# First attention's projections placed between the last token job's steps; constants, bias rows, routing and weight loads of a fused kernel rearranged

## The chip, the cores and the metric

The kernel runs on one core of a Trainium2 chip. The metric is the device time of one execution in microseconds (us). The core's engines each run a list of instructions of their own and wait for each other through semaphores: TensorE (PE) multiplies and transposes into PSUM, VectorE (DVE) and ScalarE (ACT) read PSUM and SBUF, GpSimd (POOL) reads SBUF alone, and SyncE (SP) issues most of the DMA transfers. POOL issues the indirect ones.

## What is computed

Images (4, 32, 128, 128) become 256 tokens each by an 8x8 patch convolution, then go through two layers of linear attention and a feed-forward part (`tok`), and with 32 text tokens form h of (4, 288, 192). Four blocks follow, each added to h:

```
h = h + attn(layernorm(h))      # talking heads: 12x12 mixes before and after the softmax, reaction term
h = h + ffn(layernorm(h))       # attention of 12 heads, then 8 experts, the best 2 for each token
h = h + attn1(layernorm(h))     # one head, normalised over a whole image
h = h + ffn1(layernorm(h))      # 8 experts, the best 1 for each token
```

The experts' part of a token: `top_k` of its 8 logits, and the sum over the chosen experts e of `weight * (act(t @ w1[e] + b1[e]) @ w2[e] + b2[e])`. All is float32.

## The kernel before

Everything is one program, written engine by engine; what an engine does stands in the order in which its function says it, and the order across engines is set by semaphores alone. Tiles of 96 rows are used from h on (12 of them, three for each image b; NT = 3, TT = 12, B = 4), tiles of 128 rows before it.

**Token stage.** JOBS = 8 jobs (2 layers x 4 images) run as a pipeline by `step`: at step s the engines work on job s (`now`), s-1 (`last`), s-2 (`second`), s-3 (`third`) and s-4 (`fourth`). `fourth` holds the last normalisation and the head for an image of the second layer: PE turns the tokens (`turn_tokens`, L477) and multiplies by the head's weights (`token_heads`, L575), DVE adds the bias row into h (L1449), takes statistics, and writes the normalised rows to z (`ln_apply_at`, L1372). POOL computes each reciprocal root (`power`, L1971). There are 12 steps, 0 to 11. In step 11 only `fourth` of image 3 is left.

**First attention's projections.** PE waits for `fused_consts` (POOL's constants) and `ld_fused` (loads). Then for each image it turns z (`turn_first`, L641) and computes queries and keys (L653) and values (L660) in `qkv96(5, ...)`. ACT keeps turned tokens and queries (L1166, L1176), DVE keys and values (L1509, L1512). Ahead of these copies DVE has a block of constants (L1527 to L1535). POOL, once the last image's tokens are turned, clears the padding of `vpad` (L1993), writes a row of ones into `kT` (L1995), fills `ones`, `pt`, `rs` and `iota8` (L1997 to L2001), releases `fused_consts`, adds the projection's bias row to all of h in one instruction (L2005), and then makes the mixed queries (L2014) that the loop of scores (L688) reads.

**Second attention.** A loop over NU = 112 row blocks u: POOL masks queries (L2046), PE computes scores and turns them (L771, L781), DVE and ACT keep them in `PT[i % 3]`, PE multiplies by the values (L797). Ahead of the loop POOL adds a bias row to all of z in one instruction (L2035).

**Mixture of experts**, `mixture(s)` for s = 0 (2 choices, 26 slots of 128 rows) and s = 1 (1 choice, 16 slots). SP loads the first weights of all experts into `w1all` (L2153; over the space of `PT`), stores the tokens (L2179) and loads second weights (L2159), in this order. DVE's `route(s)` finds for each token its slot: PE counts with a triangular matrix (L870, L871), DVE copies the counts (L1679), sums them over tiles by repeated doubling (L1686, L1687), finds each expert's slots (L1692 to L1698) and each slot's expert (L1702 to L1705), each token's place (L1707 to L1724), and writes one-hot matrices (L1726 to L1731). PE multiplies these (L881), and DVE writes row numbers to `slot_row` (L1744). POOL then gathers rows by them (L2062; it waits also for the stored tokens), PE turns them (L893, L894), and the loop over pairs of slots starts (L903). DVE copies the chosen expert's weights to `w1s` (L1752). While PE waits it runs products that nobody reads, `idle_products(n)` (L435): 5 ahead of L881, and after it 8 for s = 0 and 3 for s = 1.

## Time and profile before

| | us |
|---|---|
| median of 3 runs (977.39 to 982.63) | 979.68 |
| the profiled execution | 979.99 |
| its span, first to last instruction | 978.1 |
| PE busy | 915.4 (94%) |
| DVE busy | 526.3 (54%) |
| ACT busy | 437.1 (45%) |
| POOL busy | 258.0 (26%) |

The profile's page gives sums for the whole span. The sections that matter here were read from the trace: its timeline (the instructions of an engine in order of time, with the idle time ahead of each and what ended it), its chain of waits (followed back from the last instruction), and its windows (busy time of each engine and TensorE's granted clock in a stretch, 1.00 for 2.4 GHz and 0.50 for 1.2 GHz). A time like "at 186.47" counts from the span's start. Matmuls are pipelined, so the start of the next row says more about a group than its own length.

### The profile page before, as it was taken

The numbers are of one execution on the slowest core, as the hardware profiler recorded it, in microseconds if no ns is written. First come the engines' busy times: TensorE is split into PE (matmuls) and PEld (weight loads), VectorE is DVE, ScalarE is ACT, GpSimd is POOL, SyncE is SP. The second block draws the span as 40 slices with busy tenths as digits, with TensorE's granted clock in tenths as the row PEclk, the third lists the DMA queues.
The fourth block names the chain that finished last, engine by engine and source line by source line (L and its number), as shares of the span: only waits on it lengthen the run. The fifth ranks groups of instructions, "written<-read, shape, count | busy, mean of one in ns | idle before, by whom it ended". The sixth has DMA issues, their size and how long they took to land.

```text
span 978.1 us, 21132 instructions
## 1 busy us (share of the span) xinstructions
PE 915.4 (94%) x7346; PEld 731.3 (75%) x7347; DVE 526.3 (54%) x1682; ACT 437.1 (45%) x1158; POOL 258.0 (26%) x392
## 2 busy tenths in 40 slices
PE   7999998599999999998999999878999998988996
PEld 3588887378888888887676666665999975876995
DVE  0588888734445446452556666585344346455333
ACT  0366774135544545442246666421445524322452
POOL 1100001413322323220323333112454411003431
PEclk9999999699999999998999999968999989979998
DMA  9900000200000000000000000086111149042113
GB/s 320 318 11 1 2 1 1 98 0 2 2 2 2 2 2 2 2 2 3 1 1 1 1 1 1 1 167 214 48 44 42 43 98 185 1 167 97 44 36 89
DMA packets 31068, 50.27 MB, mean 51 GB/s; under 512 B 4540, under 2 KB 21868, under 8 KB 30988
## 3 DMA queue, kind: packets, MB, share of 16 engines
q1 hardware_dynamic: 26764, 40.55, 14.5%
q0 software_dynamic: 4224, 8.66, 2.7%
q8 instruction: 50, 0.82, 0.3%
q14 instruction: 30, 0.25, 0.1%
HBM read 41.13 MB, written 8.06 MB: 50 GB/s over the span
## 4 chain that ended last, share of the span: by engine, by line
PE 86%; DVE 8%; ACT 2%; issue 1%; DMA 1%; POOL 1%; SPq 0%; ACTq 0%; DVEq 0%; POOLq 0%
PE bank L688 12%; PE bank L940 9%; PE bank L697 7%; PE bank L771 6%; PE bank L903 6%; PE bank L706 4%; PE bank L781 4%; PE bank L653 3%; PE bank L913 3%; PE bank L797 2%; PE bank L435 2%; PE bank L660 2%; PE bank L547 1%; PE bank L443 1%; PE bank L556 1%
## 5 line engine op out<-in xcount | busy, mean ns | idle before, releaser
L688 PE MATMUL bank<-low,qg 96*120 96x288 f32 x464 | 133.4, 410 | 0.5 <-DVE low L1512 0.5
L1549 DVE TENSOR_REDUCE nm<-bank 120x1 f32<-120x288 f32 x116 | 53.0, 457 | 109.7 <-PE bank L688 108.2
L2014 POOL TENSOR_TENSOR qg<-low,wlT 96x240 f32<-96x240 f32 x116 | 68.8, 595 | 163.2 <-PE bank L688 143.8
L1190 ACT ACTIVATE pt<-bank,nm 120x288 f32<-120x288 f32 x116 | 58.0, 500 | 108.5 <-DVE nm L1549 108.1
L1971 POOL TENSOR_TENSOR rstd<-ve,mhalf 96x3 f32<-96x3 f32 (+1 forms) x44 | 34.9, 793 | 261.4 <-DVE ve L1362 261.4
L697 PEld LDWEIGHTS bank<-wms,pt 121*96 121x96 f32 x696 | 84.9, 162 | 16.6 <-issue 0.6
L697 PE MATMUL bank<-wms,pt 121*96 121x120 f32 x696 | 90.0, 265 | 0.4 <-ACT big L1201 0.4
L688 PEld LDWEIGHTS bank<-low,qg 96*120 96x120 f32 x464 | 76.7, 183 | 18.0 <-issue 2.1
L940 PE MATMUL bank<-low,big 128*128 x504 | 87.7, 329 | 0.8 <-ACT big L1276 0.7
L940 PEld LDWEIGHTS bank<-low,big 128*128 128x128 f32 x504 | 81.6, 189 | 4.2 <-issue 4.2
L771 PE MATMUL bank<-low,qg 96*126 96x288 f32 x224 | 75.8, 421 | 0.9 <-DVE low L1512 0.9
L1259 ACT ACTIVATE yT<-bank,nm 126x288 f32<-126x288 f32 x112 | 55.6, 499 | 46.2 <-DVE nm L1638 46.1
L2062 POOL DMA_INDIRECT big<-tokens,slot_row x42 | 46.2, 1100 | 113.8 <-PE bank L894 61.5
L1276 ACT ACT_TABLE_LOAD x21 | 26.9, 1283 | 105.7 <-PE bank L913 105.7
L1638 DVE TENSOR_REDUCE nm<-bank 126x1 f32<-126x288 f32 x112 | 50.4, 453 | 40.1 <-PE bank L771 40.0
L1752 DVE COPY low<-big 128x1152 f32 x42 | 31.9, 762 | 67.3 <-PE bank L903 64.1
L2046 POOL TENSOR_TENSOR qg<-low,hmask 96x126 f32<-96x126 f32 x112 | 43.9, 393 | 91.5 <-PE bank L771 91.3
L1276 ACT ACTIVATE big<-bank,low 128x128 f32<-128x128 f32 x252 | 67.2, 398 | 0.3
L903 PE MATMUL bank<-big,low 128*128 128x128 f32 x504 | 65.4, 279 | 0.6 <-DVE big L1766 0.6
L903 PEld LDWEIGHTS bank<-big,low 128*128 128x128 f32 x504 | 60.4, 191 | 3.5 <-DVE big L1766 0.8
L781 PEld LDWEIGHTS bank<-ident,yT 126*96 126x96 f32 x336 | 39.5, 126 | 21.4 <-ACT yT L1259 3.7
L781 PE MATMUL bank<-ident,yT 126*96 126x126 f32 x336 | 54.1, 269 | 0.4 <-ACT yT L1259 0.3
(251 smaller groups left out, 1702.9 us busy)
## 6 DMA issues: line engine op xcount, KB each, us to landing
low<-in_ew SPq DMA_DIRECT2D x16, 579.0 KB, 7.6
big<-in_ew SPq DMA_DIRECT2D x4, 1152.0 KB, 14.3
big<-in_patches SPq DMA_DIRECT2D x4, 1024.0 KB, 13.6
big<-in_patches SPq DMA_DIRECT2D x7, 512.0 KB, 8.0
big<-in_ew SPq DMA_DIRECT2D x4, 768.0 KB, 20.4
tokens<-y SPq DMA_DIRECT2D x3, 864.0 KB, 18.6
z<-results SPq DMA_DIRECT2D x8, 216.0 KB, 4.0
low<-in_qkv_w SPq DMA_DIRECT2D x2, 768.0 KB, 10.9
```

Source lines behind the costliest of these rows:

```text
L688: mm = pe.matmul(bank[v % 3][0:MR, 0:N], qg[v % 4][0:r, k, :], kT[0:r, k, N * b:N * b + N], start=(k == 0), stop=(k == CK - 1))
L697: mm = pe.matmul(bank[3 + v % 2][0:CP, MR * c:MR * c + MR], pt[v % 4][:, CP * c:CP * c + CP], wms[v % 4][:, :], start=True, stop=True)
L771: pe.matmul(bank[u % 3][0:HC * n, 0:N], qb[u % 4][:, 0:HC * n], kT[0:CP, o, N * b:N * b + N], start=True, stop=True).then_inc(mh_s, 1)
L781: mm = pe.transpose(bank[3 + u % 3][0:CP, HC * n * c:HC * n * (c + 1)], P_rows[u % 4][0:HC * n, CP * c:CP * c + CP], ident[0:HC * n, 0:HC ...
L903: mm = pe.matmul(half[p][q][:, f, :], w1s[p][:, 128 * (HH * q + f):128 * (HH * q + f) + 128], xsT[p][:, 1 - q, :], start=(first and f == 0 ...
L940: mm = pe.matmul(bank[6 + p][:, 0:C], hidS[p][:, f, :], w2all[:, bass.ds(e, 1), C * f:C * f + C], start=(f == 0), stop=(f == FC - 1))
L1190: act.activation(pt[v % 4][0:MR, :], bank[v % 3][0:MR, 0:N], ACT.Exp, bias=nm[v % 4][0:MR, :], accum_out=sums[v % 4][0:MR, :]).then_inc(tk ...
L1259: act.activation(P_rows[u % 4][0:HC * n, :], bank[u % 3][0:HC * n, 0:N], ACT.Exp, bias=nm[u % 4][0:HC * n, :]).then_inc(mh_exp, 1)
L1276: ins = act.activation(hidS[p][:, f, :], bank[2 + 2 * p + q][:, 128 * (f % HH):128 * (f % HH) + 128], func, bias=w2all[:, bass.ds(e, 1), F ...
L1549: dve.tensor_reduce(nm[v % 4][0:MR, :], bank[v % 3][0:MR, 0:N], AX.X, ALU.max, negate=True)\
L1638: dve.tensor_reduce(nm[u % 4][0:HC * n, :], bank[u % 3][0:HC * n, 0:N], AX.X, ALU.max, negate=True).then_inc(mh_max, 1)
L2014: pool.tensor_tensor(qg[u][0:CP, :, :].rearrange("p k (h n) -> p k h n", h=H), qT[0:CP, :, n0:n0 + RT].unsqueeze(2).to_broadcast([CP, CK, ...
```

## The change

1. The token stage has 11 steps. PE's `turn_first` of images 0 and 1 and the queries of image 0 come after step 10, then `turn_tokens` of image 3, the keys of image 0, `token_heads` of image 3 and the values of image 0; then images 1 to 3 as before. ACT and DVE follow the same order. DVE's constants stand at the start of step 10.
2. POOL fills `ones`, `pt`, `rs` and `iota8` at the start of the program. `vpad`'s padding and the bias row of h go image by image, behind the image's queries. The bias row of z goes tile by tile into the second attention's loop, one tile every 8 row blocks.
3. `route(s)`: the doubling is replaced by one `tensor_tensor_scan`; a triangular matrix with 1 subtracted saves one subtraction; each slot's expert is computed last; one of the one-hot matrices is written by ACT.
4. `w1all` is loaded in two halves for s = 0, each when the second attention has left its space; `PT`'s three parts change places so that the lower half is left first. After L881 there are 4 idle products instead of 8 for s = 0.

```diff
@@ tensor
-            for step in range(JOBS + 4):
+            for step in range(JOBS + 3):
...
             turn_first(0)
-            for b in range(B):
+            turn_first(1)
+            qkv96(5, wqkv96[0], [0], keys=False, values=False)
+            turn_tokens(2 * L, B - 1)
+            qkv96(5, wqkv96[0], [0], queries=False, values=False)
+            token_heads(B - 1)
+            qkv96(5, wqkv96[0], [0], queries=False, keys=False)
+            for b in range(1, B):
...
             free_banks()
+            pe.wait_ge(pads_ready, 1 + B)
...
-                idle_products((8, 3)[s])
+                idle_products((4, 3)[s])
@@ scalar
+            def tile_places(s):
+                act.wait_ge(tile_known, s + 1)
+                act.activation(of_token(s)[:, :, 0, :], one_of_tile(s), ACT.Identity,
+                               scale=consts[:, K_P1:K_P1 + 1]).then_inc(of_slots, 1)
@@ vector
+                if step == JOBS + 2:
+                    constants()
...
-                while d < r:
-                    dve.tensor_copy(new[:, 0:d, :], old[:, 0:d, :])
-                    link(dve.tensor_tensor(new[:, d:r, :], old[:, d:r, :], old[:, 0:r - d, :], ALU.add))
...
+                link(dve.tensor_tensor_scan(before.rearrange("p e g -> p (e g)"),
+                                            not_first[s].rearrange("p e g -> p (e g)"), totals, 0.0, ALU.mult, ALU.add))
@@ gpsimd
+            for b in range(B):
+                t0, t1 = NT * b, NT * b + NT
+                pool.wait_ge(act_evac, free_at[("qk", 5, b, 0, CK - 1)])
+                pool.memset(vpad[0:CP, t0:t1, :, HD:HP], 0.0).then_inc(pads_ready, 1)
+                pool.tensor_tensor(h[:, t0:t1, :], h[:, t0:t1, :],
+                                   row[0:CP, R_P0:R_P0 + C].unsqueeze(1).to_broadcast([CP, NT, C]), ALU.add)\
+                    .then_inc(first_bias, 1)
...
+                if u % 8 == 4 and u // 8 < TT:
+                    i = u // 8
+                    pool.tensor_tensor(z[:, i, :], z[:, i, :], row[0:CP, R_P1:R_P1 + C], ALU.add)\
+                        .then_inc(bias_added, 1)
@@ sync
-                    sp.wait_ge(dve_evac, free_at[("proj", R_P1, B - 1, NT - 1)])
-                    load_w1(0)
+                    sp.wait_ge(mh_o, HG * (B - 1))
+                    load_w1(0, 0, EX // 2)
+                    sp.wait_ge(mh_o, HG * B)
+                    load_w1(0, EX // 2, EX)
```

PE's order at the end of the token stage, before: image 3's tokens and heads (second L477 and L575) stand ahead of all turns of z (L641).

```order
L565 MATMUL bank<-low 128x128 x8
L477 MATMUL bank<-ident,y 128x128 x2
L575 MATMUL bank<-headw,yT 96x192 x2
L575 MATMUL bank<-headw,yT 64x192
L477 MATMUL bank<-ident,y 128x128 x2
L575 MATMUL bank<-headw,yT 96x192 x2
L575 MATMUL bank<-headw,yT 64x192
L641 MATMUL bank<-ident,z 96x96 x12
L653 MATMUL bank<-yT,wqkv_0 96x288 x8
L660 MATMUL bank<-wqkv_0,yT 96x192 x6
```

The same place now (L493 is the turn of tokens, L591 the heads, L657 the turn of z, L669 and L676 the projections):

```order
L581 MATMUL bank<-low 128x128 x8
L493 MATMUL bank<-ident,y 128x128 x2
L591 MATMUL bank<-headw,yT 96x192 x2
L591 MATMUL bank<-headw,yT 64x192
L657 MATMUL bank<-ident,z 96x96 x12
L669 MATMUL bank<-yT,wqkv_0 96x288 x4
L493 MATMUL bank<-ident,y 128x128 x2
L669 MATMUL bank<-yT,wqkv_0 96x288 x4
L591 MATMUL bank<-headw,yT 96x192 x2
L591 MATMUL bank<-headw,yT 64x192
L676 MATMUL bank<-wqkv_0,yT 96x192 x6
L657 MATMUL bank<-ident,z 96x96 x6
```

Twelve turns of z and image 0's queries moved ahead of image 3's tokens, its keys ahead of image 3's heads.

DVE's order at the start of the first `route`, before:

```order
L1809 TENSOR_TENSOR h<-h,z 96x1152
L1679 COPY big<-bank 96x384
L1686 COPY big<-big 96x8
L1687 TENSOR_TENSOR big<-big 96x184
L1686 COPY big<-big 96x16
L1687 TENSOR_TENSOR big<-big 96x176
L1686 COPY big<-big 96x32
L1687 TENSOR_TENSOR big<-big 96x160
L1686 COPY big<-big 96x64
L1687 TENSOR_TENSOR big<-big 96x128
L1686 COPY big<-big 96x128
L1687 TENSOR_TENSOR big<-big 96x64
```

The same place now (the scan is the row of L1738; the counts that PE made are added in L1744):

```order
L1856 TENSOR_TENSOR h<-h,z 96x1152
L1736 COPY big<-bank 96x192
L1738 SCALAR_TENSOR_TENSOR big<-not_first,big 96x192
L1742 TENSOR_TENSOR big<-big,consts 96x72
L1744 TENSOR_TENSOR big<-big,bank 96x192
L1747 TENSOR_REDUCE tiles_of<-big 96x8
L1749 TENSOR_TENSOR big<-tiles_of,consts 96x64
L1750 TENSOR_REDUCE end_of<-big 96x8
L1751 TENSOR_TENSOR start_of<-end_of,tiles_of 96x8
```

Ten instructions became one, and the copy ahead of them has half its elements.

SP's order around the first mixture, before:

```order
L2153 DMA big<-in_ew 32x8x384
L2153 DMA big<-in_ew 96x8x384 x2
L2153 DMA big<-in_ew 32x8x384
L2153 DMA big<-in_ew 64x8x384 x2
L2179 DMA tokens<-y 96x12x192 x2
L2159 DMA low<-in_ew 128x1158 x4
```

And now, from the second half of the loads on:

```order
L2203 DMA big<-in_ew 32x4x384
L2203 DMA big<-in_ew 96x4x384 x2
L2203 DMA big<-in_ew 32x4x384
L2203 DMA big<-in_ew 64x4x384 x2
L2231 DMA tokens<-y 96x12x192 x2
L2209 DMA low<-in_ew 128x1158 x4
```

The same four rows of L2203 stand once more ahead of these. Each of six loads became two of half its size, and all twelve may leave before the second attention's outputs are projected.

## Rows read from the trace of the kernel before

**Rows 1.** The page: shares of the chain that ended last, by engine
```profile
PE 86%; DVE 8%; ACT 2%; issue 1%; DMA 1%; POOL 1%; SPq 0%; ACTq 0%; DVEq 0%; POOLq 0%
```
**Rows 2.** Timeline, PE: start, length, instructions, [idle before <-releaser]
```profile
175.10 0.69 PE L477 MATMUL bank<-ident,y 128*128 128x128 f32 x2 [2.53 <-DVE y L1372]
...
186.47 2.15 PE L641 MATMUL bank<-ident,z 96*96 96x96 f32 x12 [7.58 <-POOL iota L2001]
...
195.56 0.66 PE L641 MATMUL bank<-ident,z 96*96 96x96 f32 x6
...
201.89 0.66 PE L641 MATMUL bank<-ident,z 96*96 96x96 f32 x6
...
214.70 1.69 PE L688 MATMUL bank<-low,qg 96*120 96x288 f32 x6 [0.49 <-DVE low L1512]
```
**Rows 3.** Timeline, DVE, end of the token stage
```profile
170.35 0.42 DVE L1383 TENSOR_TENSOR low<-low,bank 128x256 f32<-128x256 f32 x1 [0.52 <-PE bank L565]
...
181.69 3.70 DVE L1372 TENSOR_SCALAR z<-h,mv,rstd 96x192 f32<-96x192 f32 x3 [0.96 <-POOL rstd L1971]
```
**Rows 4.** Timeline, POOL, the same place
```profile
181.60 2.01 POOL L1993 MEMSET low<- 96x2304 f32 x1
...
186.38 5.06 POOL L2005 TENSOR_TENSOR h<-h,row 96x2304 f32<-96x2304 f32 x1
```
**Rows 5.** Windows: length, busy PE, PEld, DVE, ACT, POOL, granted clock, DMA share, GB/s
```profile
174.00:175.00 1.00, 0.00 (x0) 0.00 (x0) 0.94 (x6) 0.00 (x0) 0.38 (x1) 0.50 0.00 0
...
669.00:673.00 4.00, 4.00 (x7) 1.61 (x6) 1.54 (x2) 0.00 (x0) 1.94 (x2) 0.58 1.03 402
```
**Rows 6.** Timeline, DVE, routing of the first mixture
```profile
654.20 0.55 DVE L1679 COPY big<-bank 96x384 f32<-96x384 f32 x1 [0.42 <-PE bank L871]
...
656.95 0.23 DVE L1692 TENSOR_TENSOR big<-big,consts 96x72 f32<-96x72 f32 x1
...
657.97 0.36 DVE L1702 TENSOR_TENSOR big<-end_of,consts 1x208 f32<-1x208 f32 x1
...
658.85 0.15 DVE L1707 TENSOR_TENSOR start_of<-end_of,tiles_of 96x8 f32<-96x8 f32 x1
...
659.24 0.35 DVE L1710 TENSOR_TENSOR big<-big 96x192 f32<-96x192 f32 x1
...
662.73 0.54 DVE L1728 TENSOR_SCALAR big<-big,consts 96x624 bf16<-96x624 f32 x1
...
663.91 3.35 DVE L1731 TENSOR_TENSOR low<-lanes,lane 96x3072 bf16<-96x3072 bf16 x1
...
668.71 0.19 DVE L1744 SCALAR_TENSOR_TENSOR slot_row<-big 128x26 uint32<-128x26 f32 x1
```
**Rows 7.** Timeline, PE, start of the first mixture
```profile
658.68 6.16 PE L435 MATMUL bank<-ones 128*128 128x512 f32 x10
667.32 0.79 PE L881 MATMUL bank<-big,low 96*128 96x52 bf16 x24 [2.47 <-DVE low L1731]
667.95 8.81 PE L435 MATMUL bank<-ones 128*128 128x512 f32 x16
...
677.93 0.94 PE L903 MATMUL bank<-big,low 128*128 128x128 f32 x6 [0.60 <-DVE big L1766]
```
**Rows 8.** Timeline, SP's DMA queue: issue of the first mixture's w1
```profile
640.34 7.37 SPq L2153 DMA_DIRECT2D big<-in_ew  x6
```
**Rows 9.** Timeline, POOL: the first mixture's first gather
```profile
670.75 1.12 POOL L2062 DMA_INDIRECT big<-tokens,slot_row  x1 [28.01 <-DMA tokens<-y]
```
**Rows 10.** Chain of waits, start of the second mixture: start, us, what
```profile
886.92 0.19 DVE slot_row L1744
...
887.98 1.03 POOL big L2062
...
889.31 2.63 DMA big<-tokens,slot_row
```
**Rows 11.** The page: a costly group: busy, mean ns of one, idle before it
```profile
L2046 POOL TENSOR_TENSOR qg<-low,hmask 96x126 f32<-96x126 f32 x112 | 43.9, 393 | 91.5 <-PE bank L771 91.3
```

More of the change, by code:

```diff
@@ L245, in build @@
             .rearrange("p (a n) -> p a n", a=3)
+        tri_less = sb("tri_less", [CP, CP])
+        not_first = [sb(f"not_first{i}", [CP, EX, TT * CHOICES[i]]) for i in range(2)]
         tiles_of = sb("tiles_of", [CP, EX])
@@ L643, in turn_first, with qkv96 @@
                     done(mm, "act")
-            def qkv96(n, w, batches=range(B)):
+            def qkv96(n, w, batches=range(B), queries=True, keys=True, values=True):
                 for b in batches:
                     pe.wait_ge(act_evac, free_at[("yT", n, b, CK - 1)])
-                    for j, reader in ((0, "act"), (1, "dve")):
+                    for j, reader in ((0, "act"),) * queries + ((1, "dve"),) * keys:
                         for o in range(CK):
@@ L655, in qkv96 @@
                             done(mm, reader)
-                    for i in range(NT):
+                    for i in range(NT if values else 0):
                         t = NT * b + i
@@ L1126, in token_queries @@
                 act.activation(q_v[:, t, :], q_v[:, t, :], ACT.Exp).then_inc(q_exp, 1)
-            for step in range(JOBS + 4):
+            for step in range(JOBS + 3):
                 now, last, second, third, fourth = jobs_at(step, 0, 1, 2, 3, 4)
@@ L1177, in queries @@
                             .then_inc(act_evac, 1)
-            evac96(5, batches=[0])
-            for b in range(B):
+            evac96(5, batches=[0, 1])
+            queries(5, HD ** -0.5, [0])
+            gain_shift(2 * L, B - 1, V_GF, V_BF)
+            for b in range(1, B):
                 if b < B - 1:
@@ L1332, in _ @@
             evac96(11, batches=[1, 2, 3])
+            tile_places(1)
             act.wait_ge(gate_e, 2)
@@ L1402, in _, with constants @@
             dve.wait_ge(ld_row, 16)
+            def constants():
+                dve.wait_ge(ld_fused, LD_FUSED)
+                dve.wait_ge(fused_consts, 1)
+                dve.tensor_scalar(lanes[:, :], consts[:, K_LO:K_LO + 128], 128.0, None, ALU.add)
+                dve.wait_ge(scan_ones, 1)
+                for s in range(2):
+                    dve.memset(not_first[s][:, :, 0:1], 0.0)
+                dve.tensor_scalar(tri_less[:, :], tri, -1.0, None, ALU.add).then_inc(route_consts, 1)
+                dve.wait_ge(spare_zeroed, 4)
+                for s in range(2):
+                    dve.tensor_scalar(spare_row[s][:, :, :], spare_row[s][:, :, :], vec[:, V_SPARE + s:V_SPARE + s + 1], None,
+                                      ALU.add).then_inc(spare_ready, 1)
+                dve.wait_ge(spare_ready, 2)
+                dve.tensor_tensor(wmix[:, :], wmix[:, :], wdelta[:, :], ALU.mult).then_inc(wmix_ready, 1)
+                dve.tensor_scalar(lam_a[:, :], lam[:, :], -2.0, 1.0, ALU.mult, ALU.add).then_inc(wmix_ready, 1)
+                dve.tensor_scalar(lam_b[:, :], lam[:, :], 3.0, None, ALU.mult).then_inc(wmix_ready, 1)
+                dve.wait_ge(wmix_ready, 3)
             def keep_context(l, b):
@@ L1452, in token_heads @@
                 ln_stats(h, range(NT * b, NT * b + NT), CP)
-            for step in range(JOBS + 4):
+            for step in range(JOBS + 3):
                 now, last, second, third, fourth = jobs_at(step, 0, 1, 2, 3, 4)
+                if step == JOBS + 2:
+                    constants()
                 if third:
@@ L1503, in three, with keys, values @@
                 return range(NT * b, NT * b + NT)
+            def keys(n, b):
+                for o in range(CK):
+                    ps = take(("qk", n, b, 1, o))
+                    dve.tensor_copy(kT[0:CP, o, N * b:N * b + N], ps[0:CP, 0:N]).then_inc(dve_evac, 1)
+            def values(n, vdst, b):
+                for t in three(b):
+                    ps = take(("v", n, t))
+                    dve.tensor_copy(vdst(t), ps[0:CP, 0:C].rearrange("p (h d) -> p h d", h=H))\
+                        .then_inc(dve_evac, 1)
             def keys_values(n, vdst):
                 for b in range(B):
[L1507 to L1513 removed]
+                    keys(n, b)
+                    values(n, vdst, b)
             def head_values(t):
@@ L1963, in _ @@
                         .then_inc(st_y[s][p], 16)
+            pool.memset(ones[:, :], 1.0)
+            for i in range(4):
+                pool.memset(pt[i][:, :], 1.0)
+                pool.memset(rs[i][:, :], 1.0)
+            pool.iota(iota8[:, :], [[1, EX]], base=0, channel_multiplier=0, allow_small_or_imprecise_dtypes=True)\
+                .then_inc(fused_consts, 1)
             for s in range(2):
@@ L1979, in _ @@
             power(3, range(TT + 6, TT + 8), 128)
-            for step in range(1, JOBS + 4):
+            for step in range(1, JOBS + 3):
                 last, third, fourth = jobs_at(step, 1, 3, 4)
```

150 lines of the change are left out of this document (66 added, 84 removed).

## The prediction

> **What bounds the kernel now.** I read the chain of waits first, then PE's timeline wherever the chain leaves PE, then the engine it leaves PE for, and last the windows for TensorE's clock. The chain is on PE for 86% of the span [rows 1], so an edit pays only where PE stands still, or where it does work that is there to pass the time. The change touches three such places.
>
> Place A is the seam between token stage and first attention [rows 2]. PE waits 2.53 us for image 3's normalised tokens (its work before that ended at 172.57), multiplies them, and then waits 7.58 us, until POOL's `iota` at 186.47. The reader should see that z of images 0 to 2 was there all this time. The first scores start at 214.70, and their short wait names DVE's last copy of values, so PE's work is what counts in between.
>
> Place B is the start of the first mixture [rows 6, 7]: DVE's routing ends after PE's ten products of nobody, PE waits 2.47 us, and then comes another block of such products, 8.81 us. The loop starts at 677.93. The gather of rows, which the loop needs, did not wait for DVE but for the stored tokens [rows 9], which SP could issue only after w1, and w1 alone occupied its queue from 640.34 to 647.71 [rows 8]. Place C is the same start of the second mixture, where nothing but the routing is shortened.
>
> **A: the projections between the last steps.** From 172.57 PE has left: four turns of z and the projections of four images, one turn of tokens, one set of heads. An image costs 6.33 us from turn to turn (201.89 - 195.56) at the full clock [rows 2], so four cost 25.3. The tokens and the heads took 0.69 and 2.4 us at a granted clock of 0.50 [rows 5]; at 1.00 I take half, 1.5 together. Sum 26.8. Waits that the new order brings: ACT must copy turned z before the queries, about 0.5; image 3's tokens may be late, 0.2 to 0.9, of which below; the last copy of values, 0.49 as now [rows 2]. I take 1.3 together. The scores would start at 172.57 + 26.8 + 1.3 = 200.7 instead of 214.70: 14.0 gained.
>
> What may be late next: DVE's constants stand now ahead of image 3's feed-forward sum (170.35, for which DVE had been idle 0.52 us [rows 3]). They are nine short instructions, about 1.5 us by the small rows around them, 1.0 of it after that idle time. So image 3's tokens are normalised not just ahead of 175.10 [rows 2] but near 176.0. PE is then busy with two turns of z (1.0), 0.5 of waiting and image 0's queries (1.9), that is until 176.0: the wait is about nothing, and without that cover it would be 3.5. (The queries are a third of the 5.8 that an image takes behind its turn.) z of image 3 is needed only when PE comes to its turn, after image 1's projections, near 188, and should be there near 184. Its write took 3.70 us beside POOL's memset [rows 3, 4]; POOL now starts that memset after it, and DVE is the only one there.
>
> POOL: `ones`, `pt`, `rs` and `iota` go to the program's start, where it has nothing to do for over 20 us: nothing. The padding costs 2.01 / 4 = 0.5 and the bias row 5.06 / 4 = 1.27 for an image [rows 4], 1.8 behind the queries of the last image. PE has still that image's keys and values to do, two thirds of the 5.8, 3.9 us, and the first mixed query is ready before they end. If it weren't, the scores would wait up to 1.
>
> **B: first mixture.** DVE's routing from the copy of counts (654.20) to the start of the last one-hot matrix (663.91) and its end, 3.35 later, gives 667.26 [rows 6]. Taken out: the doubling, from 654.75 to 656.95, 2.2 us; the slots' experts, 657.97 to 658.85, 0.88, now after the matrix; one of the additions over 192 elements with its gap, 0.39; half of the copy, 0.2; the matrix given to ACT, 0.46 of its 0.54 [rows 6], as such rows overlap by some 0.08. Added: the scan. No row shows a scan. Its nearest row is the sum of 192 elements, 0.35; the far end is the row of 624 elements, 0.54 [rows 6]. I take 0.5, near the far end, since a running sum can't be quicker than a plain one; up to 1.6 would be covered, as the next paragraphs say. The sum is 2.2 + 0.88 + 0.39 + 0.2 + 0.46 - 0.5 = 3.6: the matrix ends at 663.7.
>
> The Trainium skill says in "DVE: opcode table, instruction layouts, handler registers and perf-mode slots", section "Datapath and trigger behaviour", that the built-in scan runs at half throughput. By it the scan would cost an estimated 0.55 us here, and 0.35 in C; no run here shows it yet.
>
> PE meanwhile runs its ten products until 664.84 [rows 7], so the matrices are multiplied there and not at 667.32: 2.5 gained, and 1.1 of DVE's 3.6 is hidden. This cover also takes up a dear scan, or a slow ACT: ACT's matrix has 3.35 us of DVE's beside it. `slot_row` is written 1.58 after the product's start [rows 6, 7], at 666.4. With w1 loaded during and right behind the loop of row blocks, the tokens' store no longer stands behind 7.4 us of w1, and is no longer what the gather waits for. In the second mixture, where `slot_row` was the last, the gather began 0.87 after it, the second gather 1.33 later, and that one landed 2.63 later [rows 10]. So here: 667.3, 668.6, and both rows there at 671.3; with a turn the loop starts at 671.6, against 677.93: 6.3 gained. The eight products took 8.81 us with about 3.5 of slow clock among them [rows 5, 7], so (8.81 - 1.75) / 8 = 0.88 each at the full one; four take 3.5, until 669.1. That is inside the wait for the gather: they cost nothing, and eight would have cost 1.
>
> The Trainium skill, "SBUF — State Buffer", section "SBUF: two separate sides", speaks against this: POOL can't write an indirect transfer's descriptors while DVE copies from SBUF to SBUF, and DVE's copies of expert weights now fall on both gathers. With its figures (about 620 ns alone, 3100 beside such a copy) the loop would start an estimated 2.5 later. The trace has the same overlap in the second mixture, and the landing of [rows 10] was measured under it, so I keep 6.3.
>
> **C: second mixture.** Half the tiles: four steps of doubling and not five, on half the elements. Scaled from the rows of B by count and size: doubling 1.4, experts 0.7, one addition 0.3, the matrix for ACT 0.25, the copy 0.1, less a scan of 0.35: 2.4. DVE's last matrix is half as long too, so PE's ten products end about where it does and hide at most 0.6. Gain 2.4, with ends 1.8 and 2.8.
>
> **Bias row of z, w1 early.** Twelve adds of 5.07 / 12 = 0.4 us in POOL's loop; POOL stands idle 91.5 us beside 43.9 of work there [rows 11] and works three blocks ahead. Nothing gained at the old place (PE was busy with projections), nothing lost at the new one. w1 (8 x 128 x 1152 x 4 bytes = 4.7 MB) travels while nobody else loads.
>
> **TensorE's clock** is what can take part of it back. At 174 it had fallen to 0.50 after PE's pause of 2.53, and at 669 to 673 it was 0.58 on the mean after the pause of 2.47 [rows 5, 7]. The latter cost nothing in the loop, since the products of nobody took the slow stretch. Now B has 2.2 us of waits between 669.1 and 671.6 and C about 3, both directly ahead of a loop that is bound by PE. A slow stretch of 3.5 us there costs 1.75. A can lose the same if two turns of z don't keep the clock up. Of three chances I take one: -1.75.
>
> **Sum.** 14.0 + 6.3 + 2.4 - 1.75 = 21.0 against the profiled execution's 979.99 gives 959.0; the median of the runs lies 0.3 lower, so 958.7.
>
> **Rivals.**
> - *All three slow stretches come* (or a long one at a loop's start, as from 174 on): -3.5 more, 962.2. For it: two pauses of 2.5 brought two falls. Against it: after 172.57 PE is fed at once. It is inside the forecast's own range.
> - *B gives little* (0 to 3): the early w1 doesn't leave early, or something else than `slot_row` and the tokens comes last, second weights for instance. 962.0 to 965. For it: the row of the gather shows only the last of several waits. Against it: w1, tokens and second weights came together, at a DMA share of 1.03 as late as 669 to 673 [rows 5]; with w1 gone the rest is over sooner.
> - *A gives only the removal of POOL's constants*: image 3's chain (DVE's sums, POOL's root, DVE again) is late and PE stands with all behind it, as PE takes its list in order. Then 7.6 of 14.0, and the time is 965. Against it: z of images 0 and 1 covers 3.4 us of its 3.5.
> - *Slower*: POOL's adds to z in the loop of row blocks. Each sits ahead of a masked query; if an add stops DVE or the query, PE stands. 12 adds must bring 21 + 5 us, 2.2 each, to end over 984.6; from 1.75 each the whole gain is gone. POOL and DVE do block each other (3.70 for three writes of z beside a memset), but in the loop DVE reads PSUM, and one add is 0.4 us long, with three blocks of lead.
> - *The change doesn't do what it says*: z of image 0 is held by something that the trace doesn't name, PE waits as before: only C and part of B, 972 to 977.
>
> **Chances.** Forecast with its slow stretches (956 to 962.5): 0.66. B gives little: 0.12. A in part: 0.10. Both: 0.03. More than forecast (below 955.5): 0.04. Not as it says: 0.03. Slower: 0.02. The range 955.5 to 965.0 leaves about 0.15 out. A measurement of this kernel can tell 0.5%, 4.9 us, from no change: faster by more 0.95, within 0.03, slower 0.02.
>
> **What would show it.** A: PE's first turn of z near 172.6, the first scores near 200.7, the granted clock at 1.00 through 174 to 177. A wait of PE for `ln_y` of image 3 over 1 us, or POOL named ahead of the first scores, proves a step wrong. B: the first half of w1 issued inside the loop of row blocks, the gather released by DVE's `slot_row`, 2.5 us less to the one-hot product and 6.3 to the loop. C: the routing 2.4 shorter. In the loop of row blocks the period of PE must not change. A loop's first pair of slots over 9 us long means a slow clock. Wrong altogether would be a scan over 1.6 us, or a gather that waits for transfers.

## The result and the profile after

| | before | changed | ratio, 95% interval |
|---|---|---|---|
| median of four runs, us | 979.51 (977.39 to 982.63) | 955.33 (954.56 to 956.42) | 0.9751 (0.9723 to 0.9780) |
| profiled execution, us | 979.99, span 978.1 | 954.65, span 952.8 | |
| mean granted clock in it | 0.961 | 0.974 | |

The change gains 24.2 us in the medians and 25.3 in the two profiled executions. The forecast was 958.7 with a range from 955.5 to 965.0, so the time lies 0.2 below the range. Six more runs of the changed kernel (median 955.01, 953.83 to 959.53) leave it there.

The seam first. The timeline of PE in the changed kernel (start, length, instructions; in brackets the idle time before them and what ended it), against [rows 2]:
```profile
172.29 1.19 PE L657 MATMUL bank<-ident,z 96*96 96x96 f32 x12
173.53 2.18 PE L669 MATMUL bank<-yT,wqkv 96*96 96x288 f32 x8
175.55 0.38 PE L493 MATMUL bank<-ident,y 128*128 128x128 f32 x2
175.78 2.10 PE L669 MATMUL bank<-yT,wqkv 96*96 96x288 f32 x8
177.72 1.28 PE L591 MATMUL bank<-headw,yT 128*96 128x192 f32 x6
...
200.10 4.12 PE L711 MATMUL bank<-low,qg 96*120 96x288 f32 x16 [0.49 <-DVE low L1567]
```
No row up to the heads has a bracket: the pauses of 2.53 and 7.58 us are gone, and the first scores start at 200.10 (forecast: 200.7). DVE and POOL in the same place, against [rows 3, 4]:
```profile
169.84 0.37 DVE L1448 TENSOR_SCALAR spare_row<-spare_row,vec 128x26 f32<-128x26 f32 x2
...
170.70 0.42 DVE L1417 TENSOR_TENSOR low<-low,bank 128x256 f32<-128x256 f32 x1
...
174.81 0.59 DVE L1406 TENSOR_SCALAR y<-low,mv,rstd 128x128 f32<-128x128 f32 x2
...
181.80 0.96 DVE L1406 TENSOR_SCALAR z<-h,mv,rstd 96x192 f32<-96x192 f32 x3 [0.17 <-POOL rstd L2026]
```
```profile
196.22 0.57 POOL L2054 MEMSET low<- 96x576 f32 x1 [3.89 <-ACT low L1201]
196.75 1.41 POOL L2055 TENSOR_TENSOR h<-h,row 96x576 f32<-96x576 f32 x1
198.12 2.26 POOL L2064 TENSOR_TENSOR qg<-low,wlT 96x240 f32<-96x240 f32 x4
```
DVE's constants moved image 3's sum (170.70) by 0.56 us and not by 1: the two rows differ by 0.35, and this execution's token stage ran 0.2 ahead. Image 3's tokens are ready at 175.40, and PE turns them at 175.55, right behind image 0's queries. z of image 3 takes 0.96 where it took 3.70 beside POOL's memset. The first mixed queries are under way at 198.12, two microseconds before the first scores.

The start of the first mixture, PE, against [rows 7]:
```profile
641.37 6.12 PE L451 MATMUL bank<-ones 128*128 128x512 f32 x10
647.33 0.79 PE L906 MATMUL bank<-big,low 96*128 96x52 bf16 x24
647.95 3.68 PE L451 MATMUL bank<-ones 128*128 128x512 f32 x8
652.72 0.30 PE L918 MATMUL bank<-ident,big 128*128 128x128 f32 x1 [1.09 <-DMA big<-tokens,slot_row]
...
654.07 0.33 PE L918 MATMUL bank<-ident,big 128*128 128x128 f32 x1 [0.94 <-DMA big<-tokens,slot_row]
...
654.38 1.10 PE L928 MATMUL bank<-big,low 128*128 128x128 f32 x6
```
DVE's routing there, and POOL's first gather, against [rows 6, 9]:
```profile
637.27 0.55 DVE L1738 TENSOR_TENSOR_SCAN big<-not_first,big 96x192 f32<-96x192 f32 x1
637.86 0.23 DVE L1742 TENSOR_TENSOR big<-big,consts 96x72 f32<-96x72 f32 x1
638.01 0.61 DVE L1744 TENSOR_TENSOR big<-big,bank 96x192 f32<-96x192 f32 x1
```
```profile
649.85 1.12 POOL L2112 DMA_INDIRECT big<-tokens,slot_row  x1 [24.42 <-DVE slot_row L1791]
```
The count of the first mixture starts at 635.25 (652.57 before), the one-hot product at 647.33 (667.32), the loop at 654.38 (677.93): the distance from count to product shrinks by 2.67, that from count to loop by 6.23. POOL's gather now waits for DVE and no longer for the stored tokens. In the second mixture the distance from count to the loop shrinks by 2.13.

What the forecast has no line for is seen in first attention's tail, which the change doesn't touch. Windows of the kernel before (us; busy time of PE, PEld, DVE, ACT, POOL with counts; granted clock, DMA share, GB/s):
```profile
453.00:457.00 4.00, 3.03 (x88) 2.70 (x92) 0.78 (x3) 0.00 (x0) 0.00 (x0) 0.61 0.02 4
457.00:461.00 4.00, 4.00 (x70) 3.60 (x62) 0.77 (x3) 0.00 (x0) 0.00 (x0) 0.53 0.00 0
```
and of the changed kernel, for the same work some 15 us earlier:
```profile
438.00:442.00 4.00, 2.63 (x113) 2.44 (x117) 0.78 (x3) 0.33 (x1) 0.00 (x0) 1.00 0.00 0
442.00:446.00 4.00, 3.47 (x71) 2.77 (x64) 1.34 (x5) 0.00 (x0) 0.00 (x0) 1.00 0.01 4
```
The clock column is the one to read: 0.61 and 0.53 before, that is a long stretch at 1.2 GHz, and 1.00 after, with PE no busier. Same instructions, same waits: from the first scores to the idle products of L435 (L451 now) 251.75 us before, 249.06 after. This is 2.69 us. The stage of the second bias and the first moments gives another 1.67, the end of the kernel 0.58. Against that stand the slow stretches at the two loops' starts, which the forecast did price:
```profile
655.00:659.00 4.00, 4.00 (x33) 3.55 (x32) 2.01 (x9) 1.80 (x4) 0.72 (x1) 0.58 0.16 49
866.00:870.00 4.00, 3.96 (x30) 3.65 (x31) 1.63 (x7) 0.81 (x2) 1.18 (x2) 0.57 0.16 49
```
Both came; measured to the end of the first pair of slots behind each, they cost 1.34 and 1.23. So the profiled pair adds up: 14.6 (scores) + 2.69 + 6.23 - 1.34 + 1.67 + 2.13 - 1.23 + 0.58 = 25.3.

### The profile page after: what moved, and what is told of

It is laid out like the page before. It is cut to its first block, busy times and chain, and to the rows that moved or that the text cites. A ratio compares the mean times of both kernels' runs of the same rounds, so it can differ in the third digit from the quotient of the medians.

```text
span 952.8 us, 21130 instructions
## 1 busy us (share of the span) xinstructions
PE 902.7 (95%) x7338; PEld 726.1 (76%) x7339; DVE 514.7 (54%) x1665; ACT 438.9 (46%) x1160; POOL 260.8 (27%) x411
## 4 chain that ended last, share of the span: by engine, by line
PE 88%; DVE 7%; ACT 2%; issue 1%; DMA 1%; POOL 0%; SPq 0%; ACTq 0%; DVEq 0%; POOLq 0%
PE bank L711 12%; PE bank L965 9%; PE bank L720 7%; PE bank L794 6%; PE bank L928 6%; PE bank L729 4%; PE bank L804 4%; PE bank L938 4%; PE bank L669 3%; PE bank L820 2%; PE bank L676 2%; PE bank L451 2%; PE bank L563 2%; PE bank L459 1%; PE bank L501 1%
## 5 line engine op out<-in xcount | busy, mean ns | idle before, releaser
L2121 POOL DMA_INDIRECT results<-big,slot_row x42 | 41.6, 990 | 47.4 <-DVE big L1823 47.1
```

## The experiments

The theory was: 20.4 us of the gain are the terms of the forecast, and what is over comes from TensorE's clock in stages that the change only shifts in time. The rival: the parts are worth something else than their terms. Sixteen runs; first each part alone.

**The seam alone** (the kernel before, with the new order of PE, DVE, ACT and POOL at the seam; routing and w1 as before).

> The kernel before with part A alone: the interleaved end of the token stage, GpSimd's constants early, its pads and bias rows image by image. Routing, scan and w1 as before. Theory (terms add up): first scores near 200.1 us as in the changed kernel, 14.6 earlier than in the kernel before, and the same distance kept to the end; time 965. The changed kernel gained another 2.7 us in first attention's tail, where the granted clock had been 0.50 at 454 to 460 in the kernel before and was 1.00. If that came from the earlier start (part A), this run shows it too, 962.5 us, with the clock at 1.00 there; if the fall of the clock there varies from execution to execution, it may be there or not, and the median lies between, 963 to 965. Rival (A's gain is bound to the rest of the change): under 12 us.

Measured: 963.03 us (958.96 to 968.44), ratio 0.9849 (0.9816 to 0.9882), 17.3 us gained. From the last but one heads to the first scores it is 29.07 us, exactly as in the changed kernel, against 43.46: 14.4. The rest of the median, 2.9, is the size of the tail's term, and in its profile the clock stands at 1.00 there (249.06 from scores to idle products). The interval of this run reaches from 11.6 to 18.0 us, though, so the median alone would also bear 14.4 and nothing more. The rival of under 12 us is out.

**GpSimd's constants early, nothing else.**
```
 (ahead of the spare rows, at the start of POOL's program)
+pool.memset(ones[:, :], 1.0)
+for i in range(4): pt[i], rs[i] to 1.0
+pool.iota(iota8[:, :], ...).then_inc(fused_consts, 1)
 (behind the token stage)
-the same lines
```


> The kernel before, with GpSimd's memsets of ones, pt, rs and its iota moved to the start of the program and nothing else. Rival of the prediction ('A gives only the removal of POOL's constants'): PE's pause of 7.58 us goes, 7.6 us gained, 972 us. My theory: less, since VectorE writes image 3's z beside GpSimd's memset until 185.4 and only then its constants and the keys; with 8 banks PE gets about one image ahead and stops. First scores 207 to 210 instead of 214.7, 5 to 7 us gained, 973 to 975 us.

Measured: 974.62 us (969.85 to 978.50), ratio 0.9943 (0.9918 to 0.9969). The median looks like my theory, but the trace refutes it: the first scores start at 212.62, only 2.3 us nearer to the heads than before. PE, DVE and POOL show why:
```profile
179.08 2.16 PE L641 MATMUL bank<-ident,z 96*96 96x96 f32 x12
...
191.66 6.07 PE L653 MATMUL bank<-yT,wqkv 96*96 96x288 f32 x12 [3.13 <-DVE low L1509]
```
```profile
181.95 3.44 DVE L1372 TENSOR_SCALAR z<-h,mv,rstd 96x192 f32<-96x192 f32 x3 [0.96 <-POOL rstd L1977]
185.31 0.21 DVE L1527 TENSOR_SCALAR lanes<-consts 96x128 bf16<-96x128 f32 x1
185.45 5.21 DVE L1530 TENSOR_SCALAR spare_row<-spare_row,vec 128x26 f32<-128x26 f32 x2
```
```profile
181.86 2.02 POOL L1999 MEMSET low<- 96x2304 f32 x1
...
185.56 5.06 POOL L2005 TENSOR_TENSOR h<-h,row 96x2304 f32<-96x2304 f32 x1 [0.57 <-DVE z L1372]
```
PE starts 7.4 earlier, gets one image ahead, waits 3.13 for DVE's copies, and then runs 12 products at 1.2 GHz in 6.07 us. DVE is late because two writes of 128x26 took 5.21 us (0.37 in the changed kernel): POOL's addition of the bias row to all of `h` ran from 185.56 to 190.62, and DVE's second write ended at 190.66. That is how the Trainium skill describes it in "SBUF — State Buffer", section "Who interferes with whom": a `tensor_scalar` in one of its fast modes and a GpSimd instruction take the same pair of ports, and whichever comes second stands until the first is done. The removal of a wait handed it to the next engine. The other 3.4 us of the median are, as with the seam, not in this stage: the tail took 249.05 here too.

**Routing alone, and w1 early alone.** The first has the scan, ScalarE's matrix, the experts behind the matrix and four idle products for eight; the second has
```
-sp.wait_ge(dve_evac, free_at[("proj", R_P1, B - 1, NT - 1)])
-load_w1(0)
+sp.wait_ge(mh_o, HG * (B - 1))
+load_w1(0, 0, EX // 2)
+sp.wait_ge(mh_o, HG * B)
+load_w1(0, EX // 2, EX)
```


> The kernel before with the routing alone: one scan, ScalarE's matrix, slot experts behind the matrix, four idle products for eight. w1 is loaded as before, so the tokens' store stands behind it. Theory (scan and early w1 need each other): one-hot product of the first mixture 2.5 us earlier, but its loop starts 0 to 1.5 us earlier, as the gather waits for the stored tokens; second mixture 2.1 earlier. Together 2.1 to 3.6 us, 976 to 977.5. Rival (routing alone is worth what B and C gave together, 8.4): 971.

> The kernel before with w1 of the first mixture loaded early, in two halves, and nothing else. Theory: slot_row is as late as before (668.7), the two gathers follow it and land near 673.5, but eight idle products hold PE until 676.8; the loop starts 0.5 to 1.5 us earlier, 978.5 us. Rival (early w1 alone carries B): 6 us, 973.5. Second rival (early w1 disturbs the row-block loop's loads and stores): over 981.

Measured: routing 980.16 us (977.38 to 985.11), ratio 0.9999 (0.9974 to 1.0024); w1 982.11 (976.80 to 986.70), ratio 1.0009 (0.9979 to 1.0040). With the routing alone the one-hot product is 2.74 earlier against the count, and then PE waits longer than before, since the tokens' store still stands behind w1:
```profile
663.99 0.79 PE L898 MATMUL bank<-big,low 96*128 96x52 bf16 x24
664.62 3.68 PE L450 MATMUL bank<-ones 128*128 128x512 f32 x8
675.19 0.45 PE L910 MATMUL bank<-ident,big 128*128 128x128 f32 x1 [6.89 <-DMA big<-tokens,slot_row]
```
and the loop starts at half the clock: measured from the count, it starts 0.7 earlier than before, but the first pair of slots ends 1.5 later. With w1 alone POOL's gather follows DVE, but PE is held by its own eight idle products, partly at the slow clock, and the loop starts 1.0 later, where 0.5 to 1.5 earlier was expected:
```profile
671.79 1.22 PE L881 MATMUL bank<-big,low 96*128 96x52 bf16 x24 [3.73 <-DVE low L1731]
672.83 9.52 PE L435 MATMUL bank<-ones 128*128 128x512 f32 x16
682.18 0.27 PE L893 MATMUL bank<-ident,big 128*128 128x128 f32 x1
```
The second mixture's one-hot product comes 2.4 earlier in the routing's profile, and 1.0 of it is left behind the first pair of slots, as this loop too starts at half the clock. Together with the 1.5 lost in the first mixture this comes to nothing, as in the median.

**Routing and early w1 together, seam as before.**

> The kernel before with the routing and the early w1 together, the seam and the bias row of z as before. Each alone gave nothing (980.2 and 982.1 against 980.3). Theory (B needs both: the gathers wait for the later of slot_row and the stored tokens, and eight idle products hold PE behind them): first mixture's loop 6.2 earlier, second 2.1, 8.3 in all less falls of the clock at the loop starts, 972.5 to 975. Rival (the two are worth something only together with the seam): 978 or more.

Measured: 971.73 us (970.95 to 975.31), ratio 0.9919 (0.9889 to 0.9948): 8.6 gained, where the two alone gave nothing. The loop starts 6.3 earlier against the count, the second 2.3. In its profile 5.0 and 1.0 of that are left behind the first pairs of slots, and another 2.3 lie in stages that the edit doesn't touch. So B is one edit on two engines' queues, DVE's routing and SP's loads, and it needs no seam. Seam alone (17.3) and this (8.6) make 25.9, the whole gave 24.2 and 26.2 in its two comparisons: the two halves add up within the spread.

**Both kernels again**, the one before once, the changed one six times.

> The kernel before, unchanged, profiled once more. It samples where TensorE's clock falls. In two of the profiles without part A (this kernel and the routing alone) it stood at 0.50 in first attention's tail from 453 to 460, in the third (early w1) from 455 to 463, and in none of the three with a changed seam. Theory (a fall depends on where the pauses lie in time, so it belongs to the placement, and changes as an execution starts a little earlier or later): it falls here too if the first scores start within 0.6 us of 214.7, and is open otherwise. Rival (chance alone): half the profiles show it.

> The changed kernel, unchanged, timed in more rounds and profiled again. Twenty-five executions of the kernel before lay between 977.9 and 986.3 us with mean granted clocks from 0.963 to 0.954, median 980.3. If the clock's falls make that spread, the changed kernel spreads as wide, with a median of 955 to 958 and its long executions at the lower clocks; the gain is then 23 to 25 us. Rival (the first four runs caught it at its best): a median of 959 or more, where the prediction put it.

Measured: the kernel before 984.57 us in this one execution, with slow stretches at 455 to 463, 475 to 480, 800 to 811 and 820 to 824; its first scores started at 215.81. The changed kernel 955.01 (953.83 to 959.53), ratio 0.9734 (0.9700 to 0.9767), clock from 0.975 in the short runs to 0.970 in the longest. In the experiments' comparisons 64 runs of the kernel before have a median of 980.6 and lie between 977.9 and 987.6, the three longest with a mean clock of 0.954, the six shortest with 0.962 to 0.966. The spread goes with the clock.

**The new seam put back to the old times.**
```
+idle_products(16)
 turn_first(0)
 turn_first(1)
```


> The changed kernel with sixteen idle products ahead of PE's first turn of z, which take 16 x 0.88 = 14.1 us at the full clock: first attention starts where it did in the kernel before, near 214.2, and everything else is changed. Theory (part of the unpredicted gain lies in where first attention's tail and the later stages fall in time): the clock falls in the tail as in all four profiles of kernels with the old seam, and the time is over 955.0 + 14.1 = 969.1, near 971 to 973. Rival (the extra 2.7 us is mere chance of an execution, not bound to the placement): 969 to 970 in the median, no fall at 450 to 457.

Measured: 972.59 us (968.54 to 977.36), 17.6 over the changed kernel. From the last but one heads to the first scores it is 42.87 us, so the added work delays everything behind it by 13.8. The profile has the fall in the tail:
```profile
454.00:458.00 4.00, 3.03 (x83) 2.70 (x76) 0.78 (x3) 0.00 (x0) 0.00 (x0) 0.51 0.00 0
458.00:462.00 4.00, 3.46 (x39) 2.64 (x30) 1.12 (x4) 0.00 (x0) 0.00 (x0) 0.64 0.00 0
```
and another at 474 to 482. Yet the shortest of its runs is 14.7 over the shortest of the changed kernel: at its best the delay costs little more than itself.

**The same, with the tail's waits filled**, and **the kernel before with them filled.** The two added lines stand in the loop over the tail's stages, and act only there.
```
+pe.wait_ge(tk_exp, NV)
+short_products(0, {"u2": 2, "z2": 3, "w0": 2, "w1": 4, "p1": 2, "p2": 3}.get(f"{stage}{i}", 0))
 if stage == "u":
```


> The changed kernel with the sixteen long idle products ahead of the seam, which took it to 972.6 us, and the sixteen short ones in the tail's waits. Theory: no fall in the tail, 969 to 970.5, so that the delay costs its own 14.5 us and little else. Rival (the surplus of 3 us lies elsewhere than in the tail): 972 or more.

> The kernel before with sixteen short idle products in the waits of first attention's tail and nothing else. Theory (pauses make the fall; the place in time only decides whether it shows): the clock stays at 1.00 from 445 to 466, the tail takes 249.1 us from first scores to the idle products as in the changed kernel and not 251.75; 2.7 us less in the profile, 977 to 979 in the median, unless another fall takes its place behind it. Rival (the fall belongs to that place in time, whatever PE does): 251.7 again, 981.

Measured: 968.21 us (967.97 to 972.54) for the shifted kernel, 4.4 below the one without; four of its six runs lie within 0.31 us. Its tail:
```profile
454.00:458.00 4.00, 4.00 (x89) 3.73 (x90) 1.64 (x7) 0.00 (x0) 0.00 (x0) 1.00 0.00 0
458.00:462.00 4.00, 3.91 (x88) 3.18 (x87) 1.35 (x5) 0.00 (x0) 0.00 (x0) 1.00 0.02 4
```
The kernel before: 980.40 us (976.86 to 982.67), ratio 0.9998 (0.9979 to 1.0016), no gain in the median, though its profiled tail takes 249.08 with the clock at 1.00 and the lead of 2.3 us holds to the second loop. Both show that filled waits take this fall away, as do the two other kernels with a filled tail below: from scores to idle products all four take 249.1. What that is worth in the medians is less sure. For the shifted kernel the two ratios to the kernel before, 0.9900 (0.9870 to 0.9930) unfilled and 0.9885 (0.9856 to 0.9914) filled, overlap, and in the kernel before the median shows nothing. That the pauses make the fall is shown, its share in the medians is not.

**The loops' starts filled**, with long products (six for four and three, and one between the two turns) and with short ones (0.22 us, sized to the waits; here the tail too). The lines are those of the second.
```
 idle_products((4, 3)[s])
+short_products(turn[0] % 8, (4, 7)[s])
 ...
+short_products(7, 3)      (between the two first turns of slots)
```


> The changed kernel with PE's waits ahead of both mixture loops filled: six idle products for four and three, and one more between the two turns of slots. Theory (the slow stretches at 655 to 658 and 867 to 870 come from these waits, and cost 1.34 and 1.23 us): the clock stays at 1.00 at both loop starts, the loops start as before or 0.1 to 0.3 later, 2.0 to 2.5 us gained, 953. Rival (the falls come from elsewhere, from the routing's pauses before): they stay, and the time is that of the changed kernel or 0.5 over it.

> The changed kernel with short idle products (128x128, 0.22 us by a quarter of 0.88) in PE's waits: 14 of them in first attention's tail, 4 behind its six long ones, 4 and 7 ahead of the mixtures' first turn of slots, 3 between their two first turns; each group shorter than the wait it stands in. Theory (pauses bring the falls, and a fall ahead of PE-bound work costs 1.3 to 2.9 us): no slow stretch in the tail nor at the loop starts, 2.0 to 2.5 us gained against the changed kernel where its tail was whole, and less spread upwards: 952 to 953.5. Rival (as where the larger products filled the waits: the fall only moves to a later stage): 955 to 958.

Measured: 958.01 (954.21 to 961.89) and 956.27 (955.11 to 959.09), neither better than 955.01. At the loops both did what was expected: no slow stretch, and from the one-hot product to the end of the first pair of slots 1.29 and 0.93 gained with the long products, 1.32 and 1.29 with the short ones. The stage behind the first loop gave 1.7 of it back. In the kernel with short products the bias products there took
```profile
772.90 5.97 PE L998 MATMUL bank<-b,cwT 8*96 8x192 f32 x24
```
where they take 4.14 at the full clock, and the same products at the end of the kernel took 6.39 for 4.21. It isn't shown that the filling brings this. Without such filling they took 5.42 us in the kernel before and 6.26 in its second profile, and the kernels with three scans and with the shifted seam, whose first loop starts at the full clock unfilled, spend 20.3 and 20.1 us in that stage, as both filled ones do (20.1), against 18.4. The kernel with long products had, besides, a fall at 457 to 465, ahead of its edit.

**Fewer idle products ahead of the moments**, alone and with the short ones.
```
-idle_products(9)
+idle_products(6)
 moments(0)
```


> The changed kernel with six idle products for nine ahead of the first moments of the joint stage. In the changed kernel's profiles PE ends these products at 787.1 with 3.4 us of slow clock among them, while VectorE had the row variances at 783.9 and then waited 2.54 us (3.40 in the kernel before, whose products took 10.05). Theory (a fall of the clock there costs time because the products themselves hold up the moments): moments 2.6 to 3.1 us earlier, 952 to 953. Rival (the products are needed to keep the clock up in the joint stage): more slow stretches behind them, 955 or more.

> Both edits together: short products in the waits, and six for nine ahead of the first moments. If they are independent 4.5 to 5.5 us below the changed kernel, 949.5 to 951; if one only moves the falls that the other removes, 952 or more.

Measured: 957.51 (952.60 to 960.44), and 953.90 (953.25 to 956.35), ratio to the kernel before 0.9723 (0.9698 to 0.9749). These products do stand on the path. In the changed kernel DVE has the row variances at 784.3, and the product that needs them comes behind PE's nine idle ones:
```profile
777.87 9.65 PE L451 MATMUL bank<-ones 128*128 128x512 f32 x18
787.36 0.26 PE L1002 MATMUL bank<-row_var,ones 96*96 96x3 f32 x2
```
```profile
787.72 0.16 DVE L1904 TENSOR_REDUCE bve<-bank 96x1 f32<-96x3 f32 x1 [2.44 <-PE bank L1002]
```
With six they still took 8.28 us (5.3 at the full clock), as most fell into a slow stretch, and DVE waited 1.37: 1.1 gained there, not 2.6. Both edits together are the fastest kernel here, 1.1 us below the changed one, but the two intervals (0.9698 to 0.9749 and 0.9700 to 0.9767) don't separate them.

**The cover of the routing**: the scan three times, and eight idle products for four.
```
 link(dve.tensor_tensor_scan(...))
+link(dve.tensor_tensor_scan(...))
+link(dve.tensor_tensor_scan(...))
```


> The changed kernel with the scan done three times, which adds twice 0.55 = 1.1 us to VectorE in the first mixture's routing and twice 0.35 = 0.7 in the second's. My prediction said that in the first PE's ten idle products cover up to 1.6 us of scan; in the changed kernel the one-hot product began with the end of those products, 0.8 after VectorE's last matrix. Theory: first mixture 1.1 - 0.8 = 0.3 later, second the full 0.7: 1.0 together. Rival (slot_row, the gathers and the weights are not tied to the one-hot product): nothing in either.

> The changed kernel with eight idle products for four ahead of the first mixture's loop. My prediction put their cost at 1 us, by 0.88 each. In the changed kernel four end at 651.6, PE waits 1.09 and 0.94 for the two gathers, and the loop starts at 654.4. Theory: eight end at 655.2, the first turn of slots is 2.4 late, the loop 1.5 to 1.7 late, and the slow stretch at its start (1.34 us) is gone or lies in the products, so 0.2 to 1.7 in all. Rival (the products are behind the gather anyway): nothing.

Measured: with three scans the product of the first mixture comes 0.51 later against the count, and waits for DVE:
```profile
644.20 5.35 PE L451 MATMUL bank<-ones 128*128 128x512 f32 x10
650.67 0.80 PE L906 MATMUL bank<-big,low 96*128 96x52 bf16 x24 [1.11 <-DVE low L1775]
```
In the second it comes 0.77 later. Two more scans and their gaps are 1.18 us of DVE's time; 0.7 of it goes into the time that DVE's last matrix had been ready ahead of the product (646.61 against 647.33 in the changed kernel), and 0.5 shows. The cover was 0.7 us behind a scan of 0.55, and so the forecast's "up to 1.6 would be covered" was 0.3 too much. With eight idle products the first turn of slots waits for nothing and the loop starts 1.74 later against the one-hot product, but at the full clock, so that behind the first pair 0.41 are left of it.

## Why the prediction was wrong, by its steps

*A, the seam: right in its mechanism.* Forecast 14.0, measured 14.6 in the profiles, 14.4 with the starts of the programs taken out. From PE's first turn of z to the first scores the forecast had 28.1 us, and 27.8 came; its parts are off against each other, as only 0.49 of waits shows and not 1.3, and the work is 27.3 and not 26.8. DVE's constants were dear by the forecast (1.0 us on image 3's sum, 0.56 measured). The cover it named was needed in full: without PE's work from 172.29 to 175.55, image 3's tokens, ready at 175.40, would have held it up for 3.1. Weaker was the rival "only the removal of POOL's constants", priced at 7.6: done alone, it is worth 2.3 at this place, because POOL's long additions and memsets stop DVE. I had read that effect in one row (3.70 for three writes) and not applied it to the rows behind it.

*B, first mixture: right in its sum, 6.3 forecast and 6.23 measured,* and in its mechanism: slot_row at 648.72, gathers at 649.85 and 651.28, both loads there at 654.1. In detail the scan took 0.55 and not 0.5, and the addition that now reads PSUM 0.61 where I reckoned with 0.35 (other additions of 96x192 with an operand in PSUM, L1449, take 0.35, so that alone isn't the reason); both lay under PE's ten products. That scan and early w1 are worth something only together is shown by the runs with each alone.

*The Trainium skill* was right on the scan: "DVE: opcode table, instruction layouts, handler registers and perf-mode slots", section "Datapath and trigger behaviour", gives half throughput, and the estimates of 0.55 and 0.35 us are what both scans took. The 2.5 us estimated from the Trainium skill, "SBUF — State Buffer", section "SBUF: two separate sides", for gathers beside DVE's copies did not appear: the gathers took 1.12 and 1.10 us on POOL, where DVE copied for 1.51 from 650.02, and 0.95 and 0.94 later on. The first gather had begun 0.17 before the copy, and only the end of the copy reached the second. Two other profiles have a gather that came after the copy had begun, and they agree with the Trainium skill that it waits, but it waits for a fraction of that price. In the second profile of the kernel before, DVE and POOL:
```profile
672.36 1.51 DVE L1752 COPY low<-big 128x1152 f32 x2 [1.11 <-issue]
```
```profile
672.47 1.64 POOL L2062 DMA_INDIRECT big<-tokens,slot_row  x1 [27.37 <-DMA tokens<-y]
```
The two copies take 0.76 each. The gather ends 0.99 behind the first of them, so it waited for the copy under way and not for both; in the kernel before with the filled tail, where it came 0.33 into the copy, it took 1.42.

*C, second mixture: a little too high,* 2.13 against 2.4, inside its ends of 1.8 to 2.8.

*Bias row of z, early w1 in the loop of row blocks: right.* From the loop's first scores (500.38 before, 483.06 now) to the count it is 152.19 us in both kernels, though one add took 0.59 us and not 0.4; the rival that ended slower had nothing to hold.

*The clock: this is the step that failed.* "Of three chances I take one: -1.75." It was priced only as something that takes back, and only at the places the change touches. At these it was too small by 0.8: none at the seam, both loops, together -2.57. Left out was that the kernel before already loses time to falls elsewhere, and that an edit which moves everything behind it by 14 to 17 us may deal these anew. In the profiled pair that brought 2.69, 1.67 and 0.58, 4.9 in all. So of the 4.4 us between the forecast's 21.0 and the 25.3 of the profiled pair 4.1 are the clock's, 0.6 A's, and B and C take 0.3 back. The medians have a surplus of the same size, 2.9 for the seam alone (not clear of its interval) and 3.4 for POOL's constants alone. The fall in first attention's tail came in all five profiles with the old seam and unfilled waits (between 453 and 463), not in the one with POOL's constants early, in three of seven with the new seam (between 437 and 449), and again when idle products put the new seam back. The rows to read it from were there, in the windows over the whole span with the clock under 1.00; I looked at the clock where the change was. The chance of "more than forecast", 0.04, was too small for the same reason: a term of either sign, of 2 to 5 us, was missing from the range's low end.

What stays open is how often each stage has its fall in the kernel before. Filling the tail took it away in the profile and gave nothing in the median of twelve runs. Open is also whether the new place in time makes the tail's fall rarer or the profiles only fell out so: three of seven against five of five are few.

## What to carry to other kernels

Before pricing an edit, list the stretches of the whole span in which TensorE's clock is below full, with what PE did before them, and give the range a term of either sign for them: an edit that shifts later stages can change which of them fall. Two edits that each show nothing can be worth their full sum together, where one shortens the chain and the other takes away the transfer or the filler that ends with it; test them as a pair before dropping either. Products that keep the clock up are work on the path as soon as what they wait for is early, and in a slow stretch they last longer (nine took 9.65 us for some 7.9 at the full clock), so size them to the wait and not above it.

## What was not expected of the hardware

POOL stopped DVE for as long as its own instruction ran: two DVE writes of 128x26, 0.37 us in all when alone, took 5.21 us beside POOL's addition of 96x2304. A gather issued 0.11 us into a DVE copy took 1.64 us on POOL for the usual 0.95 to 1.12. Filling the waits ahead of the second loop kept the clock at 1.00 through its start in all three kernels so filled, where it was down in every kernel with the new routing and unfilled waits. In the stage behind the first loop the clock was down for 7 to 11 us in the filled kernels, against 4 to 5 in the changed one, but for as long in several unfilled ones too; the products of 8 rows there took up to 6.42 us for 4.14, with PE busy throughout. A slow stretch cost 1.2 to 1.7 us where PE set the pace for some four microseconds, 2.7 in the tail where it lasted seven.
